# Routed experts of a decoder layer: fp32 weights and rows instead of pairs of fp16 halves

### What does this kernel compute?

```python
x = x + attn(layernorm(x))              # shifted mix and a scan over time
x = x + xattn(layernorm(x), ctx, ctx)   # 16 heads, 77 keys for each batch
x = x + ffn(layernorm(x))

# ffn: 16 experts, the top 2 for each token
logits = xt @ Wg.T + bg
top_vals, top_idx = jax.lax.top_k(logits, 2)
rw = softmax(top_vals)
gu = einsum('th,ehf->tef', xt, Wgu) + bgu      # h = 256, f = 512
gate, up = gu[..., ::2], gu[..., 1::2]
gate = minimum(gate, 7.0); up = clip(up, -7.0, 7.0)
gated = (up + 1.0) * (gate * sigmoid(gate * 1.702))
out_e = einsum('tef,efh->teh', gated, Wd) + bd # 256 to 256
```

### What does the change do?

Weights stay in fp32 in the layout in which they are loaded; `whi` and `split` are gone. The normalised rows go as fp32 straight into the buffer that is scattered (`x3(par)`), so `rows_hi` and `low_rows` are gone, and `norm_q` of the next group no longer waits for `lo_r`. In the slots a plain load replaces the transposing one; TensorE turns the rows (`c_xt`), ScalarE copies them out of PSUM, and gate and up are a bias product and two fp32 products. The gated values are turned as before and copied once (`c_gt`), and down is a bias product and two fp32 products. The order of the slots' work on TensorE is new, and scale factors for the halves fall away.

```diff
-            def split(n, q):
-                pool.wait_ge(s["w_hi"], n + 1).then_inc(s["pool_past"], 1)
-                w = W16[:, ds(n, 1), :, :].rearrange("p a v w -> p (a v) w")
-                pool.tensor_tensor(w[:, 1], STG[:, q], w[:, 0], ALU.subtract).then_inc(s["w_split"], 1)
...
-            def low_rows(g, par):
-                pool.wait_ge(s["hi_r"], g + 1)
...
             def scatter(g, par, i0=0, i1=GT * TOPK):
                 if i0 == 0:
-                    pool.wait_ge(s["lo_r"], g + 1).then_inc(s["pool_past"], 1)
+                    pool.wait_ge(s["xn3_r"], GT * g + GT).then_inc(s["pool_past"], 1)
...
             def norm_q(g, j, first=False):
-                    if not isinstance(g, int) or g >= 3:
-                        act.wait_ge(s["lo_r"], g - 2).then_inc(s["act_past"], 1)
-                        act.wait_ge(s["t3_mm"], 2 * (g - 2)).then_inc(s["act_past"], 1)
...
-            def norm_3(g):
+            def norm_3(g, par, k):
                 act.wait_ge(s["rs3_r"], g + 1)
+                if not (isinstance(k, int) and k == 0):
+                    act.wait_ge(SCT[par], k * (16 * TOPK * GT)).then_inc(s["act_past"], 1)
                 for j in range(GT):
-                    act.activation(X3[:, j, :], X[:, ds(g * GT + j, 1), :].rearrange("p a d -> p (a d)"),
+                    act.activation(x3(par)[:, j, :], X[:, ds(g * GT + j, 1), :].rearrange("p a d -> p (a d)"),
...
             def load(n, q, first=False):
                 if not first:
-                    sp.wait_ge(s["cgu_mm"], n - (IN - 1))
+                    sp.wait_ge(s["cxt_mm"], n - (IN - 1))
+                sp.dma_start(XR[q], xs_rows[ds(row, P), 0:D]).then_inc(XRIN[q], 16)
+                if not first:
                     sp.wait_ge(s["nix_r"], n - (IN - 1))
-                sp.dma_start_transpose(XTS[q], xs_halves[ds(row, P), 0:2 * D]).then_inc(XTIN[q], 16)
...
+            def c_xt(n, k, t, dst=XTP):
+                pe.wait_ge(XRIN[k], 16 * (t + 1))
+                if dst is XTP:
+                    pe.wait_ge(s["cxt_r"], n)
+                for c in range(DC):
+                    mm = pe.transpose(dst[:, c * P:(c + 1) * P], XR[k][:, c * P:(c + 1) * P], ID32[:, :])
+                mm.then_inc(s["cxt_mm"], 1)
+
+            def c_gu(n, q, e):
+                pe.wait_ge(s["cxt_r"], n + 1)
                 pe.matmul(GUP[q], selector(n), BEX[:, 0:F], start=True, stop=False)
                 for c in range(DC):
-                    pe.matmul(GUP[q], XTS[k][:, c], w_at(e, c * 2 * PW + LOW, F), start=False, stop=False)
-                    pe.matmul(GUP[q], XTS[k][:, c], w_at(e, c * 2 * PW, F), start=False, stop=False)
-                for c in range(DC):
-                    mm = pe.matmul(GUP[q], XTS[k][:, 2 + c], w_at(e, c * 2 * PW, F), start=False,
-                                   stop=(c == DC - 1))
+                    mm = pe.matmul(GUP[q], XT[:, q, c], w_at(e, c * F, F), start=False, stop=(c == DC - 1))
                 mm.then_inc(s["cgu_mm"], 1)
...
             def c_down(n, q, e):
-                pe.wait_ge(s["cgl_r"], n + 1)
+                pe.wait_ge(s["cgt_r"], n + 1)
                 pe.matmul(YP[q][:, 0:D], selector(n), BEX[:, F:F + E], start=True, stop=False)
                 for c in range(DC):
-                    pe.matmul(YP[q][:, 0:D], GH[:, q, c], w_at(e, W_DOWN + LOW + c * E, E), start=False, stop=False)
-                    pe.matmul(YP[q][:, 0:D], GH[:, q, c], w_at(e, W_DOWN + c * E, E), start=False, stop=False)
-                for c in range(DC):
-                    mm = pe.matmul(YP[q][:, 0:D], GL[:, q, c], w_at(e, W_DOWN + c * E, E), start=False,
+                    mm = pe.matmul(YP[q][:, 0:D], GTS[:, q, c], w_at(e, W_DOWN + c * E, E), start=False,
                                    stop=(c == DC - 1))
...
             def steps(n, t, k, u):
                 four = pe.value_load(QUAD[0:1, ds(t, 1)], min_val=0, max_val=NEXP ** 4 - 1)
+                c_gu(n + 2, 0, four // NEXP ** 2 % NEXP)
+                c_xt(n + 4, k, u + 1)
+                c_down(n, 0, four % NEXP)
                 c_tg(n + 1, 1)
-                c_down(n, 0, four % NEXP)
-                c_gu(n + 3, (k + 3) % IN, u + (k + 3) // IN, four // NEXP ** 2 % NEXP)
+                c_gu(n + 3, 1, four // NEXP ** 3)
+                c_xt(n + 5, k + 1, u + 1)
+                c_down(n + 1, 1, four // NEXP % NEXP)
                 c_tg(n + 2, 0)
-                c_down(n + 1, 1, four // NEXP % NEXP)
-                c_gu(n + 4, k, u + 1, four // NEXP ** 3)
...
-            def c_gl(n, q):
-                dve.wait_ge(s["cgh_r"], n + 1)
-                dve.tensor_tensor(GL[:, q].rearrange("p c t -> p (c t)"), GTP[q][:, 0:E],
-                                  GH[:, q].rearrange("p c t -> p (c t)"), ALU.subtract).then_inc(s["cgl_r"], 1)
```

More of the change, by code:

```diff
@@ L45 @@
 EPS = 1e-5
[L46 to L51, removed]
+ONE = 1.0 / 64
+GDS = 2.0
 ALPHA, LIMIT = 1.702, 7.0
@@ L86 @@
 NPIECE = NEXP * PIECES
-A_PIECES = 2 * PIECES
-assert A_PIECES + 2 * PIECES * (NTOK // 512 - 1) == NPIECE
 A_ROOTS = 13
 assert DC * F == 2 * PW and DC * E == PW
-W_DOWN, LOW = 2 * 2 * PW, PW
-WEX = 2 * PIECES * PW
+W_DOWN = DC * F
+WEX = PIECES * PW
 def build_decoder(nc, x, cst, kvc, wexp, bexp, out):
@@ L125, in build_decoder @@
         X = sb("X", [P, TILES, D], F32)
-        W16 = sb("W16", [P, NPIECE, 2, PW], F16)
+        W32 = sb("W32", [P, NPIECE, PW], F32)
         CST = sb("CST", [P, C_ALL], F32)
-        KRAW = sb("KRAW", [P, 2, DC, B, KEYS], F16)
-        KCUR = sb("KCUR", [P, 2, DC, 2, QH4, KEYS], F16)
+        KWORDS = DC * 2 * QH4 * KEYS // 2
+        KS = sb("KS", [P, 3 * KWORDS], F32)
+        KCUR = KS[:, 0:2 * KWORDS].bitcast(F16).rearrange("p (a m v h k) -> p a m v h k", a=2, m=DC, v=2, h=QH4)
+        KRAW = KS[:, 2 * KWORDS:].bitcast(F16).rearrange("p (v m b k) -> p v m b k", v=2, m=DC, b=B)
         VFLAT = sb("VFLAT", [P, DC, NCH, 2, HD], F32)
@@ L147, in build_decoder @@
         SMALL = sb("SMALL", [P, 16], F32)
-        STG = sb("STG", [P, 2, PW], F32)
+        STG = sb("STG", [P, 2 * PW], F32)
         AR = sb("AR", [P, 10256], F32)
@@ L172, in build_decoder @@
         XQT = ar(4096, DC * GTOK).rearrange("p (c t) -> p c t", c=DC)
-        X3, X3T = XQ, XQT
+        X3T = XQT
         QH = ar(5120, DC * GTOK, F16).rearrange("p (b c t) -> p b c t", b=2, c=DC)
@@ L177, in build_decoder, with x3 @@
         RB = ar(8192, 2 * GT * ROW).rearrange("p (b k w) -> p b k w", b=2, k=GT)
[L179 to L184, removed]
+        def x3(par):
+            return RB[:, par, :, 0:D]
+        XR = [KS[:, at:at + D] for at in (0, D, 2 * KWORDS, 2 * KWORDS + D)]
         CG = ar(0, 2 * E).rearrange("p (b e) -> p b e", b=2)
@@ L187, in build_decoder @@
         CU = ar(1024, 2 * E).rearrange("p (b e) -> p b e", b=2)
+        XT = ar(1536, 2 * D).rearrange("p (b c t) -> p b c t", b=2, c=DC)
         CGD = ar(5120, 2 * E).rearrange("p (b e) -> p b e", b=2)
-        GH = ar(5632, E, F16).rearrange("p (b c t) -> p b c t", b=2, c=DC)
-        GL = ar(5888, E, F16).rearrange("p (b c t) -> p b c t", b=2, c=DC)
+        GTS = ar(5632, 2 * E).rearrange("p (b c t) -> p b c t", b=2, c=DC)
         CY = ar(6144, IN * D).rearrange("p (b e) -> p b e", b=IN)
@@ L206, in free @@
         def free(at, n, dt=F32):
-            v = STG[:, :, :].rearrange("p q w -> p (q w)")[:, at:at + n]
+            v = STG[:, at:at + n]
             return v if dt == F32 else v.bitcast(dt)
@@ L214, in build_decoder @@
         CWI = free(578 + 13 * NEXP, NEXP, I32)
-        w_flat = W16[:, :, :, :].rearrange("p n v w -> p (n v w)")
-        w_words = w_flat.bitcast(F32)
+        w_words = W32[:, :, :].rearrange("p n w -> p (n w)")
         Y01 = w_words[:, 0:TOPK * TILES * D].rearrange("p (i k d) -> p i k d", k=TOPK, i=TILES)
         def spare(e, n):
-            return w_words[:, e * WEX // 2:(e + n) * WEX // 2]
+            return w_words[:, e * WEX:(e + n) * WEX]
         KVC = spare(NEXP - 2, 2)
@@ L228, in build_decoder @@
         SCR = spare(7, 1)[:, F + E:]
-        w2 = w_words[:, 8 * WEX // 2:8 * WEX // 2 + 2 * 16 * D]
-        stat = w_words[:, 13 * WEX // 2 + B * D:14 * WEX // 2]
+        w2 = w_words[:, 8 * WEX:8 * WEX + 2 * 16 * D]
+        stat = w_words[:, 13 * WEX + B * D:14 * WEX]
         STAT = stat[:, 0:192].rearrange("p (b k w) -> p b k w", b=2, k=16)
@@ L293, in build_decoder @@
         MXQ = [MXP, WKP]
-        GUP, GTP, YP = [MXB[:, 0], MXB[:, 1]], [NUM, DEN], [WA, WB]
+        GUP, XTP, GTP, YP = [MXB[:, 0], MXB[:, 1]], NUM, DEN, [WA, WB]
         def cst_w(c0, n, c):
@@ L301, in build_decoder @@
         names = []
-        names += """cst_in kvc_in bex_in ind_in xin0 xin1 xin2 xin3 w_in0 w_in1 v_out v_in sct0 sct1 pads0 pads1 rin0 rin1 rin2 rin3 xts0 xts1 xts2 xts3
+        names += """cst_in kvc_in bex_in ind_in xin0 xin1 xin2 xin3 w_in0 w_in1 v_out v_in sct0 sct1 pads0 pads1 rin0 rin1 rin2 rin3 xrin0 xrin1 xrin2 xrin3
```

(149 more changed lines are left out.)

19 lines of the change are left out of this document (4 added, 15 removed).

### What does the profiler show before the change?

The page is one execution under the profiler, slowest core; times in us unless marked ns, Lnnn a source line. Parts: engine busy times, 40 slices in busy tenths (PEclk is TensorE's granted clock), DMA queues, the critical chain, the costliest instruction groups (busy, mean ns, idle before and its releaser), DMA issues.

```text
span 672.9 us, 12908 instructions
## 1 busy us (share of the span) xinstructions
PE 543.2 (81%) x3216; PEld 298.9 (44%) x3217; DVE 477.8 (71%) x1334; ACT 328.8 (49%) x707; POOL 344.9 (51%) x455
## 2 busy tenths in 40 slices
PE   1895979768888888888888889998888999999810
PEld 0574634422435353535353445554544555555400
DVE  4676635867675858485878677878866777776696
ACT  3862762375576767576776233432233433333330
POOL 4757250352936767676778523456532333333353
PEclk9997998969998989798999789999899999999955
DMA  9913000018400101010101112346753333333497
GB/s 310 320 45 24 0 6 0 1 66 281 128 0 7 64 1 63 6 64 1 64 0 64 57 39 64 82 117 149 192 125 93 76 82 71 84 94 85 138 382 274
DMA packets 93415, 62.61 MB, mean 93 GB/s; under 512 B 68338, under 2 KB 78710, under 8 KB 93240
## 3 DMA queue, kind: packets, MB, share of 16 engines
q1 hardware_dynamic: 85352, 44.12, 24.0%
q0 software_dynamic: 6864, 16.86, 7.4%
q10 hardware_dynamic: 1152, 1.06, 0.6%
HBM read 27.97 MB, written 25.56 MB: 80 GB/s over the span
## 4 chain that ended last, share of the span: by engine, by line
PE 35%; DVE 17%; SPq 14%; issue 11%; ACT 9%; DMA 8%; POOL 5%; ACTq 1%; POOLq 0%; DVEq 0%
SPq L416 7%; PE bank L1171 5%; PE bank L969 4%; PE bank L1155 4%; SPq L417 3%; SPq L412 3%; PE bank L1086 3%; PE bank L958 2%; DMA W<-in_wexp 2%; DVE X L1881 2%; ACT AR L803 2%; PE bank L1185 2%; DMA KCUR<-xs_rows 2%; PE bank L996 2%; PE bank L1016 2%
## 5 line engine op out<-in xcount | busy, mean ns | idle before, releaser
L665 POOL DMA_INDIRECT y_rows<-AR,CST x79 | 78.0, 988 | 141.1 <-ACT AR L904 127.4
L893 ACT ACTIVATE AR<-AR 128x256 f32<-128x256 f32 x79 | 32.9, 417 | 145.2 <-DVE AR L1789 145.2
L543 POOL TENSOR_TENSOR W<-STG,W 128x512 f16<-128x512 f32 (+1 forms) x48 | 55.6, 1160 | 55.7 <-ACT W L706 53.7
L622 POOL DMA_INDIRECT xs_rows<-AR,SLOT x64 | 63.3, 988 | 33.0 <-issue 18.4
L1560 DVE RECIPROCAL AR<-bank 128x512 f32<-128x512 f32 x16 | 53.7, 3357 | 16.8 <-PE bank L1155 16.7
L803 ACT ACTIVATE AR<-bank 104x1024 f32<-104x1024 f32 (+1 forms) x48 | 48.9, 1019 | 31.8 <-PE bank L1139 31.6
L1548 DVE TENSOR_REDUCE MX<-bank 128x8 f32<-128x616 f32 x64 | 48.5, 795 | 14.0 <-PE bank L1104 13.7
L1805 DVE TENSOR_TENSOR AR<-bank,AR 128x256 f16<-128x256 f32 x79 | 33.6, 425 | 30.4 <-ACT AR L897 30.0
L1789 DVE TENSOR_SCALAR AR<-bank 128x256 f32<-128x256 f32 x79 | 33.3, 422 | 23.4 <-PE bank L1296 22.1
L1303 PE MATMUL bank<-ID,AR 128*128 128x128 f32 x158 | 32.7, 288 | 13.5 <-DVE AR L1800 11.7
L1155 PE MATMUL bank<-AR,VCUR 104*32 104x512 f32 (+1 forms) x256 | 35.4, 655 | 8.5 <-ACT AR L803 6.0
(11 more groups left out here) (249 smaller groups left out, 1399.3 us busy)
## 6 DMA issues: line engine op xcount, KB each, us to landing
W<-in_wexp SPq DMA_DIRECT2D x16, 768.0 KB, 5.5
W<-y_rows SPq DMA_DIRECT2D x8, 1024.0 KB, 13.5
X<-in_x SPq DMA_DIRECT2D x4, 1024.0 KB, 12.2
out<-X SPq DMA_DIRECT2D x8, 512.0 KB, 8.2
CST<-in_cst SPq DMA_DIRECT2D x1, 1309.0 KB, 8.7
CST<-xs_rows SPq DMA_DIRECT2D x79, 1.0 KB
y_rows<-AR,CST POOLq DMA_INDIRECT x79, 2.4
xs_rows<-STG SPq DMA_DIRECT2D x9, 129.0 KB, 2.7
```

Source lines behind the costliest of these rows:

```text
L543: pool.tensor_tensor(w[:, 1], STG[:, q], w[:, 0], ALU.subtract).then_inc(s["w_split"], 1)
L622: pool.indirect_dma_start(xs_rows, bass.IndirectOffsetOnAxis(ap=SLOT[:, par, k, j:j + 1], axis=0), RB[:, par, j, :], None, bounds_check=XS ...
L665: pool.indirect_dma_start(y_rows, bass.IndirectOffsetOnAxis(ap=NIX[:, k:k + 1], axis=0), CY[:, k, :], None, bounds_check=TOPK * NTOK - 1, ...
```

### How fast was the old version?

| what | value |
|---|---|
| median of three runs | 679.47 us |
| the profiled execution's own time, and its span | 674.64 us, 672.9 us |
| busy: TensorE, VectorE, ScalarE, GpSimd | 543.2, 477.8, 328.8, 344.9 us |
| TensorE busy from 200 to 370 us, in stretches of 50 us | about 42 of 50 us |
| TensorE busy from 550 to 600 us (expert slots) | 48.24 of 50 us, granted clock 1.00 |
| ScalarE on weight pieces (two passes, x48 each) | 29.9 and 30.2 us |
| GpSimd on weight pieces (x48) | 55.6 us |

### What happened to the run time?

The kernel now needs 3.4% more time.

| | before | after |
|---|---|---|
| median of 10 runs each | 677.87 us (674.11 to 682.51) | 701.53 us (699.53 to 702.52) |
| ratio after to before, 95% interval | | 1.0339 (1.0305 to 1.0373) |
| span of the profiled execution | 672.9 us | 699.6 us |
| until the first slot's first product | 397.0 us | 386.1 us |
| from there to the last slot's first product | 236.9 us | 270.9 us |

The stretch up to the experts became 10.9 us shorter, the expert stage 34.0 us longer and the tail 3.6 us longer: 26.7 us between the two spans.

A forecast was written before the change was run, and what follows sets the result against it. The prediction took TensorE to set the pace of the 79 expert slots: 679.5 us plus 49 for the longer expert stage (286 against 237) minus 14 regained in the attention gave about 714 us, range 698 to 728.

The forecast's parts named there:

- The main cause: Expert slots on TensorE: fp32 products lengthen a slot from about 3.0 to 3.45 us, the stage about 49 us more.
- The turns of rows on TensorE: Expert slots: a pair of fp32 turns costs 0.22 us; two pairs, 0.44 us, are counted in each slot afterwards.
- most of the stage's waits hide when the turns are queued slots ahead: Expert stage: with turns queued two to four slots ahead most TensorE waits hide, leaving 5 us of waits.
- The size of the stage: Expert stage: 79 slots of 3.45 us are 273 us, with some 8 us side work and 5 us waits 286 us.
- the price of a product of 512 columns: Gate and up in a slot: an fp32 product of 512 columns costs 0.91 us, from 3.63 us for four.
- The 5 us of waits: Expert stage: TensorE's waits that remain after the change, 5 us of the 286 us.
- The attention's gain: Attention before the experts: no split work and no wait for GpSimd's subtraction, making about 14 us less.
- six waits of 1.58 us: Attention: TensorE's 1.58 us wait before the logits, behind the subtraction chain, counted six times as vanishing.
- some 2: Attention, second group: some 2 us gained, part of the about 14 us.

### Why was the prediction right in direction and too high by 12 us?

The forecast was 714 us (698 to 728) with slower at 0.94; the kernel took 701.53 us against 677.87 (ratio 1.0339).

**The main cause, as forecast: on TensorE the fp32 products cost more than the fp16 products they replace, and TensorE sets the pace of the expert stage.** With fp16 products put back in their old number, and the new order, turns, copies and loads kept, the kernel took 653.12 us, 48.4 us less than the changed kernel, and a slot fell from 3.34 to 2.71 us. One fp32 product of 512 columns took 0.86 us (1.71 for two), an fp16 product 0.22 us: two of the first cost 1.71 us, six of the second 1.30. The Trainium skill says in "FP8 and Floating Point Precision", section TensorE Precision Notes, that a true fp32 product makes four passes through the array; the trace agrees, with 0.86 / 0.22 = 3.9.

**The turns of rows on TensorE, forecast at 0.22 us a slot: right, and the whole is a little more.** With these turns left out the kernel took 678.22 us, 23.3 us less than with them. A slot was 0.21 us shorter, 16.4 us over the stage; some 4 us were two waits (0.58 and 1.70 us) and a slot at a granted clock of 0.56 when the stage begins.

**That most of the stage's waits hide when the turns are queued slots ahead: right.** The waits that the profile labels on TensorE in the stage fell from over 17 us to 2.3 us. By difference it is more: fp16 products with the row turns make a stage of 222.6 us, and less 79 x 0.22 us for those turns about 205, an estimate, against 236.9 us before. So some 32 us of waits and gaps left the old stage, which is why products worth 48 us and turns worth 17 us or more lengthen it by 34 only. Whether the new order, the plain loads or the missing subtraction on VectorE did this was not taken apart.

**The size of the stage: forecast 286 us, measured 270.9.** The mis-sized term is the slot, 3.45 us instead of 3.34, and in it the price of a product of 512 columns. The forecast divided a stretch of four in the attention, 3.63 us, by four: 0.91 us. But that stretch includes about 0.1 us that is lost at each of its two edges. Inside it, in the same trace of the kernel before, the records of the products and their weight loads follow each other at 0.43 us, two to a product, that is 0.86 us as in the slots:

```profile
251.29 0.19 PEld L1086 LDWEIGHTS bank<-AR,CST 128*128 128x128 f32 x1 [0.24 <-issue]
251.72 0.19 PEld L1086 LDWEIGHTS bank<-AR,CST 128*128 128x128 f32 x1 [0.24 <-issue]
252.15 0.19 PEld L1086 LDWEIGHTS bank<-AR,CST 128*128 128x128 f32 x1 [0.24 <-issue]
```

The 0.11 us that a slot was put too high are 8.7 us over 79 slots. The 5 us of waits were 2.3, and 79 slots have 78 distances between their starts, 3.4 us.

**The attention's gain: forecast 14 us, measured 10.9; the chain was right, its size too large.** The forecast named one chain: ScalarE and GpSimd split weights and rows, the next group's rows wait for the subtraction of the rows' halves on GpSimd, and TensorE stands before the logits behind that. It counted six waits of 1.58 us, 9.5 us, that would go. The trace has five, 7.2 us in all, of which 1.7 us stayed: 5.5 us. Another 3.1 us were gained ahead of the first of these waits (the same products began at 172.8 us before and at 169.7 after), where the forecast had some 2; the remaining 2.3 us were not taken apart. The kernel before with only the weights' split left out took 660.09 us, 16.3 us less than the kernel before, and its experts began at 383.5 us, earlier even than in the changed kernel (386.1). There the rows were still split and the wait was still in place, yet the wait before the logits fell from 7.2 to 1.7 us, as in the changed kernel. So the rows' subtraction was late because pieces of weights stood before it in GpSimd's queue, and leaving out the weights' split is enough to undo this wait. Whether dropping only the wait would have done as well is open.

**The tail, which the forecast does not mention and so leaves unchanged: 3.6 us longer.** Near the end one scatter held GpSimd for 17.5 us while VectorE's additions ran, and GpSimd's own additions, begun at 682.7 us behind it, ended last. With VectorE's additions held back until the scatters were issued that scatter took 0.97 us, but the kernel only became 1.9 us faster (699.62 us): VectorE stood 5.09 us for this, and its additions then ran slower. So that the held scatter makes the tail longer than before is read from the trace and not shown by this run; the cause stays open.

The sum of the misses, in spans: 15 us too much for the stage, 3 us too much gain and 3.6 us of tail leave 8 us; most of the rest is that the forecast added to a median of 679.47 us, where the profiled span before is that of an execution of 674.64, 4.8 us less. That the misses of the stage on one side and of the gain and the tail on the other partly cancel is luck.

### What carries over to other kernels?

Where TensorE sets the pace, count its work by the distance of starts: here a sum of two or three fp16 products was cheaper than one fp32 product, so dropping the split saved other engines' work and paid with the engine that had little to spare. The split of the weights was a price of the stage before, and leaving it out there (with a constant table in the place of the weights) was worth 16 us by itself. Take the price of a product from the distance of two starts inside a stretch, and not from the stretch divided by its products: 0.91 against 0.86 us made 8.7 us over 79 slots.

### What did the runs show of the hardware that was not expected?

- A scatter issued by GpSimd took 17.5 us instead of 0.97 while VectorE ran additions without a break (661.5 to 680.6 us); it ended at 681.4. With the additions moved behind it, it took 0.97 us with the read-back still running. The Trainium skill, "Advanced Engine Details and Errata", section GPSIMD Details, states that GpSimd shares a read and a write interface with VectorE and conflicts with its instructions that have two SBUF inputs; the additions are such instructions, and this run agrees.
- The reverse shows too: VectorE's additions took 3.32 us a chunk beside GpSimd's additions and 2.37 without them.
- After TensorE had waited 1.70 us at the start of the stage, the granted clock over the next 3.2 us was 0.56, near the lower of its two levels (1.2 of 2.4 GHz), and a slot's two products took 3.24 us instead of 1.71. The later slots ran with no wait at a granted clock of 1.00. The wait alone does not do it: with the fp16 products put back, TensorE stood 1.70 us at the same place, and the granted clock stayed at 1.00 behind it, as the row of that kernel from 394 to 396 us shows (the clock is again the third number from the end). What sets the two apart was not tested.

```profile
394.00:396.00 2.00, 2.00 (x12) 1.14 (x13) 1.42 (x4) 0.90 (x4) 0.00 (x0) 1.00 0.04 1
```
